# The fifth stream's first low-rank product in four column groups, with a new order of pieces

## The edit

1. The fifth stream's product writes the four groups of channels to four column groups of the array, each into 32 partitions of its own, instead of adding them up in one. ScalarE copies this 128 x 256 block to SBUF, and one more product with a constant 0/1 matrix (`fold`, 128 x 32) adds the four. The tanh comes behind that, in a PSUM tile of its own (`w1g`). The block lies in the buffer of the first norm's statistics.
2. The order of pieces in a step is new on TensorE, ScalarE and VectorE, with the rings' lists.
3. Three buffers (`v_m`, `rz`, `d_in`) were zeroed by GpSimd behind its third weight load; ScalarE now writes the zeros behind the first norm (of `d_in` the first columns alone), by copies with a scale of 0. The tanh of the gate moves from the start of ScalarE's work to that place too; VectorE waits for all five of the first small loads instead of three.

```diff
                 for k in range(KT):
-                    last = mm(t[0:DM, TC:2 * TC], w1[:, k, P:], lm[:, k, :], start=k == 0, stop=k == KT - 1)
+                    last = mm(t[DM * k:DM * k + DM, TC:2 * TC], w1[:, k, P:], lm[:, k, :], start=True, stop=True, skip_group_check=True)
                 a_ring.fill(last, it, "w1")
+
+            def lora_sum(it):
+                pe.wait_ge(*a_ring.empty_at(it, "w1"))
+                t = opened(a_ring, it, "w1g")
+                a_ring.fill(mm(t[0:DM, 0:TC], fold[:], quarters, start=True, stop=True), it, "w1g")
...
                 f(th, t[:, 0:TC], ACT.Tanh)
-                a_ring.empty(f(thg[0:DM, :], t[0:DM, TC:2 * TC], ACT.Tanh), it, "w1")
+                a_ring.empty(f(quarters, t[:, TC:2 * TC], ACT.Copy), it, "w1")
+
+            def lora_sum(it):
+                a_ring.empty(f(thg[0:DM, :], filled(a_ring, it, "w1g")[0:DM, 0:TC], ACT.Tanh), it, "w1g")
...
-            act.wait_ge(start_loaded, 16 * 5)
-            f(gate[:, 1:2], gate[:, 0:1], ACT.Tanh).then_inc(gate_ready, 1)
...
-            for n in ("s1", "sq", "s2", "xa"):
+            for n in ("s1", "sq", "s2"):
                 norm_a(0, n)
+            act.wait_ge(start_loaded, 16 * 5)
+            norm_a(0, "xa")
+
+            def cleared(t):
+                f(t, ones[:, 0:1].broadcast_to((P, t.shape[1])), ACT.Copy, scale=0.0).then_inc(zeroed, 1)
+
+            f(gate[:, 1:2], gate[:, 0:1], ACT.Tanh).then_inc(gate_ready, 1)
+            cleared(part_of("v_m"))
+            cleared(part_of("rz"))
+            f(d_in[:, :, :, 0:1], ones[:, 0:64].rearrange("p (k j o) -> p k j o", k=2, o=1), ACT.Copy, scale=0.0).then_inc(zeroed, 1)
...
-            dve.wait_ge(start_loaded, 16 * 3)
+            dve.wait_ge(start_loaded, 16 * 5)
...
-                if turn == NSLOT:
-                    nc.gpsimd.memset(part_of("v_m"), 0.0).then_inc(zeroed, 1)
-                    nc.gpsimd.memset(part_of("rz"), 0.0).then_inc(zeroed, 1)
-                    nc.gpsimd.memset(part_of("d_in"), 0.0).then_inc(zeroed, 1)
```

More of the change, by code:

```diff
@@ L109 @@
 A_TILES = [("s1", "act"), ("m1", "dve"), ("s2", "act"), ("i1", "dve"), ("w1", "act"), ("w2w0", "dve"), ("w2v0", "dve"), ("w2k0", "dve"),
[L110 to L114, removed]
+           ("w2w1", "dve"), ("w2v1", "dve"), ("w2k1", "dve"), ("w1g", "act"), ("v0", "act"), ("td1", "act"), ("td2_0", "act"), ("td2_1",
+           "act"), ("v1", "act"), ("w2r0", "dve"), ("w2g0", "dve"), ("w2r1", "dve"), ("w2g1", "dve"), ("k0", "act"), ("k1", "act"), ("r0",
+           "act"), ("r1", "act"), ("g0", "act"), ("g1", "act")]
+B_TILES = [("P0a", "dve"), ("P0b", "dve"), ("P1", "dve"), ("P2a", "dve"), ("P2b", "dve"), ("VT0", "act"), ("VT1", "act"), ("KT0", "act"),
+           ("KT1", "act"), ("P4a", "dve"), ("P4b", "dve"), ("P4c", "dve"), ("P4d", "dve"), ("U00", "act"), ("U01", "act"), ("U02", "act"),
            ("U03", "act"), ("U10", "act"), ("U11", "act"), ("U12", "act"), ("U13", "act"), ("N0", "act"), ("N1", "act")]
 O_TILES = [("O0", "dve"), ("O1", "dve")]
-C_TILES = [(2, "fr0", "act"), (2, "fk0", "act"), (2, "fr1", "act"), (1, "wo0", "dve"), (2, "fk1", "act"), (1, "wo1", "dve"), (1, "s1",
-           "act"), (2, "fv0", "dve"), (2, "fv1", "dve"), (1, "m1", "dve"), (1, "s2", "act"), (1, "i1", "dve")]
+C_TILES = [(2, "fr0", "act"), (2, "fr1", "act"), (2, "fk0", "act"), (1, "wo0", "dve"), (1, "wo1", "dve"), (2, "fk1", "act"), (2, "fv0",
+           "dve"), (2, "fv1", "dve"), (1, "s1", "act"), (1, "m1", "dve"), (1, "s2", "act"), (1, "i1", "dve")]
 A_DVE = ["rc", "sx", "lm", "mix_w", "mix_v", "mix_k", "mix_r", "mix_g"]
@@ L125 @@
             "o2b", "o4a", "o4b", "o4c", "o4d"]
-STATE_ACT = ["d0", "s0", "rz", "carry0", "t0", "t1", "d1", "s1", "carry1", "t2", "t3", "sq0", "std0", "sq1", "std1"]
-STATE_DVE = ["scan0", "b00", "b01", "b10", "b11", "scan1", "sum0", "mean0", "b20", "b21", "var0", "b30", "b31", "rc0", "norm0", "sum1",
-             "mean1", "var1", "og0", "rc1", "norm1", "og1"]
+STATE_ACT = ["d0", "s0", "rz", "carry0", "t0", "t1", "d1", "s1", "carry1", "t2", "sq0", "t3", "std0", "sq1", "std1"]
+STATE_DVE = ["scan0", "b00", "b01", "b10", "b11", "scan1", "sum0", "mean0", "b20", "b21", "var0", "b30", "b31", "sum1", "mean1", "rc0",
+             "norm0", "var1", "rc1", "norm1", "og0", "og1"]
 C_DVE = ["rc", "sx", "mixr", "mixk"]
@@ L262, in build @@
         pick = sb("pick", [P, B, P])
+        fold = sb("fold", [P, DM])
         eps = sb("eps", [P, 1])
@@ L304, in build @@
         st_a, std_a = part_of("st_a"), part_of("std_a")
+        quarters = st_a
         th, thg, tdh = part_of("th"), part_of("thg"), part_of("tdh")
@@ L678, in lora_two @@
             def lora_two(it, n):
+                if n == 0:
+                    pe.wait_ge(*a_ring.empty_at(it, "w1g"))
                 rows = slice(DM * ROWS_OF["r"], DM * ROWS_OF["r"] + DM)
@@ L921, in _ @@
                     feed(e, "fr", 0)
+                    feed(e, "fr", 1)
+                if s == ITS:
+                    batch_tile(0, "k00")
+                    batch_tile(0, "k01")
                 if 0 < n and has_n:
                     norm_a(n, "s1")
[L924 to L927, removed]
                 if has_b:
@@ L932, in _ @@
                     norm_a(n, "m1")
+                if has_e:
+                    feed(e, "fk", 0)
+                if 0 < n and has_n:
+                    norm_a(n, "s2")
                 if has_b:
@@ L935, in _ @@
                     products(b, "P2a")
[L936 to L941, removed]
                     products(b, "P2b")
                 if 0 < n and has_n:
-                    norm_a(n, "s2")
+                    norm_a(n, "i1")
                 if has_c:
                     out_product(c, 0)
[L947 to L950, removed]
+                if has_b:
+                    values_by_token(b)
                 if has_c:
@@ L953, in _ @@
                 if has_b:
+                    keys_by_token(b)
                     products(b, "P4a")
@@ L960, in _ @@
                     products(b, "P4d")
-                    keys_by_token(b)
                 if has_n:
@@ L965, in _ @@
                     updates(b, 0, 0)
[L966 to L970, removed]
+                if has_e:
+                    feed(e, "fk", 1)
                 if has_n:
@@ L980, in _ @@
                 if has_n:
-                    decay_in(n)
+                    lora_sum(n)
                 if has_e:
                     feed(e, "fv", 1)
+                if has_b:
+                    own_outputs(b, 0)
+                    updates(b, 1, 0)
+                if has_c:
+                    norm_c(c, "s1")
+                if s == ITS:
+                    batch_tile(0, "v0")
+                if has_n:
+                    stream(n, "v", 0)
+                    decay_in(n)
+                if has_b:
+                    outputs(b, 0, 0)
                 if has_n:
                     decay_out(n)
[L986 to L989, removed]
                 if has_c:
@@ L994, in _ @@
                 if has_b:
-                    outputs(b, 0, 0)
+                    outputs(b, 0, 1)
+                if has_n:
+                    stream(n, "v", 1)
+                if has_b:
+                    updates(b, 1, 1)
                 if has_n:
                     lora_two(n, 0)
-                    stream(n, "v", 1)
                 if has_b:
-                    outputs(b, 0, 1)
-                    updates(b, 1, 1)
+                    outputs(b, 1, 0)
+                    outputs(b, 1, 1)
+                if has_n:
+                    lora_two(n, 1)
                 if has_c:
@@ L1006, in _ @@
                 if has_n:
[L1007 to L1011, removed]
                     stream(n, "k", 0)
                     stream(n, "k", 1)
+                    stream(n, "r", 0)
                 if has_b:
                     own_outputs(b, 1)
-                if has_n:
-                    stream(n, "r", 0)
+                    outputs(b, 2, 0)
+                    outputs(b, 2, 1)
                 if has_c:
@@ L1022, in _ @@
                     batch_tile(0, "v4")
-                if has_b:
-                    outputs(b, 2, 0)
-                    outputs(b, 2, 1)
                 if has_n:
@@ L1032, in _ @@
                     batch_tile(0, "var")
+                if has_n:
+                    stream(n, "g", 0)
                 if has_b:
@@ L1035, in _ @@
                 if has_n:
-                    stream(n, "g", 0)
                     stream(n, "g", 1)
@@ L1311, in _ @@
                     feed(e, "fr", 0)
-                if has_b:
-                    by_token(b, "VT0", v_t)
-                    by_token(b, "VT1", v_t)
                 if 0 < n and has_n:
                     norm_a(n, "s1")
[L1317 to L1321, removed]
                 if has_e:
@@ L1327, in _ @@
                 if 0 < n and has_n:
-                    norm_a(n, "xa")
-                if has_e:
-                    feed(e, "fk", 1)
```

(136 more changed lines are left out.)

## The computation

```python
sx  = token_shift(xa) - xa                                   # xa = layer norm of x
xxx = tanh((xa + sx * maa_x) @ maa_w1).reshape(b, l, 5, 32)  # first low-rank product, five streams
xxx = einsum('blfd,fde->blfe', xxx, maa_w2)                  # second low-rank product
xk, xw, xv, xr, xg = xa + sx * (maa_stack + xxx)             # five mixtures
w = exp(-exp(time_decay + tanh(xw @ td_w1) @ td_w2))         # decay
r, k, v, g = xr @ Wr.T, xk @ Wk.T, xv @ Wv.T, silu(xg @ Wg.T)
out = recurrence(r, k, v, w, u)                              # 32 heads of 16
x1  = x + groupnorm(out) * g @ Wo.T
x   = x1 + sigmoid(xr2 @ Wfr.T) * (relu(xk2 @ Wfk.T)**2 @ Wfv.T)
```

## The kernel as it stood

| | |
|---|---|
| median of the runs | 3427.61 us |
| profiled execution, its own time | 3429.59 us |
| its span | 3427.8 us |
| granted TensorE clock, mean | 0.983 |
| PE busy | 3237.9 us (94%) |
| DVE busy | 2647.3 us (77%) |
| ACT busy | 1881.6 us (55%) |
| POOL busy | 233.3 us (7%) |

### Profiler output for the unedited kernel

The page is one execution under the profiler, slowest core; times in us unless marked ns, Lnnn a source line. Parts: engine busy times, 40 slices in busy tenths (PEclk is TensorE's granted clock), DMA queues, the critical chain, the costliest instruction groups (busy, mean ns, idle before and its releaser), DMA issues.

```text
span 3427.8 us, 77273 instructions
## 1 busy us (share of the span) xinstructions
PE 3237.9 (94%) x33008; PEld 2413.7 (70%) x33008; DVE 2647.3 (77%) x3721; ACT 1881.6 (55%) x3107; POOL 233.3 (7%) x460
## 2 busy tenths in 40 slices
PE   5889999999999999999999999998799899998998
PEld 4567777777777777777777777776566566665666
DVE  3888888988888888888888888886447566566566
ACT  2455555655555556555555565554345656556555
POOL 1000000000000000000000000000011010010110
PEclk9899999999999999999999999999899999999999
DMA  3123233233332332333323323324234223133221
GB/s 111 57 74 112 101 109 122 94 125 109 111 113 99 110 122 94 110 124 112 112 105 105 121 95 110 110 106 148 71 98 113 50 66 110 38 87 101 57 67 52
DMA packets 91923, 336.80 MB, mean 98 GB/s; under 512 B 16704, under 2 KB 37824, under 8 KB 65600
## 3 DMA queue, kind: packets, MB, share of 16 engines
q0 software_dynamic: 39936, 234.91, 20.9%
q1 hardware_dynamic: 51216, 93.68, 8.6%
q10 hardware_dynamic: 432, 3.28, 0.2%
HBM read 252.11 MB, written 16.78 MB: 78 GB/s over the span
## 4 chain that ended last, share of the span: by engine, by line
PE 61%; DVE 28%; ACT 7%; issue 3%; DMA 0%; SPq 0%; ACTq 0%; DVEq 0%
PE psum L719 25%; DVE rw L1624 7%; DVE rw L1607 6%; PE psum L728 5%; DVE rw L1506 5%; PE psum L894 5%; PE psum L912 4%; PE psum L864 3%; PE psum L854 3%; PE psum L884 3%; DVE rw L1512 3%; ACT rw L1201 2%; DVE psum L1714 2%; PE psum L674 2%; PE psum L869 2%
## 5 line engine op out<-in xcount | busy, mean ns | idle before, releaser
L719 PE MATMUL psum<-rw 128*128 128x256 f32 x6144 | 1408.4, 385 | 21.6 <-ACT rw L1142 9.3
L719 PEld LDWEIGHTS psum<-rw 128*128 128x128 f32 x6144 | 1151.7, 191 | 225.9 <-issue 56.3
L1624 DVE TENSOR_TENSOR rw<-rw 128x2048 f32<-128x2048 f32 x192 | 432.6, 2284 | 3.7 <-ACT rw L1201 2.5
L1714 DVE CUSTOM_DVE_ANT_0 psum<-psum,mem 128x1024 f32<-128x1024 f32 x256 | 313.5, 1225 | 85.5 <-PE psum L884 85.2
L1275 ACT ACTIVATE rest<-psum,mem 128x1024 f32<-128x1024 f32 x256 | 285.0, 1113 | 80.1 <-DVE mem L1714 78.5
L1506 DVE SCALAR_TENSOR_TENSOR rw<-psum,rw 128x256 f32<-128x256 f32 x480 | 196.7, 477 | 102.4 <-PE psum L674 50.7
L894 PE MATMUL psum<-ident,rest 128*128 128x128 f32 x2048 | 271.0, 276 | 0.2 <-ACT mem L1268 0.2
L894 PEld LDWEIGHTS psum<-ident,rest 128*128 128x128 f32 x2048 | 236.6, 142 | 38.7 <-issue 13.3
L1901 POOL DMA_DIRECT2D rw<-big_dram x192 | 101.5, 529 | 2369.0 <-PE psum L719 2357.3
L884 PE MATMUL psum<-side 128*128 128x512 f32 x512 | 212.3, 496 | 23.0 <-ACT rest L1275 20.7
L1268 ACT ACTIVATE mem<-psum 128x512 f32<-128x512 f32 x256 | 151.9, 594 | 146.4 <-PE psum L894 146.4
(11 more groups left out here) (151 smaller groups left out, 4539.6 us busy)
## 6 DMA issues: line engine op xcount, KB each, us to landing
rw<-big_dram POOLq DMA_DIRECT2D x192, 1024.0 KB, 5.1
side<-mem POOLq DMA_DIRECT2D x256, 128.0 KB, 4.1
rw<-xs_dram SPq DMA_DIRECT2D x32, 512.0 KB, 3.3
side<-mem SPq DMA_DIRECT2D x256, 64.0 KB, 2.0
rw<-rw SPq DMA_DIRECT2D x192, 64.0 KB, 1.9
xs_dram<-rw SPq DMA_DIRECT2D x24, 512.0 KB, 2.6
rw<-x_dram SPq DMA_DIRECT2D x16, 512.0 KB, 3.5
mem<-xs_dram SPq DMA_DIRECT2D x16, 512.0 KB, 4.4
```

The source lines that it names most:

```text
L719: last = mm(t[:, o * TC:(o + 1) * TC], big[:, k, P * m:P * m + P], src[:, k, 0:TC], start=k == 0, stop=k == KT - 1, skip_group_check=True)
L1624: state_dve.inc(tt(s_bd[:, half, :, :].rearrange("p c (h j) -> p c h j", h=4), own, place, ALU.mult), it, f"b{k}{half}")
L1714: maxima.inc(nc.vector.tensor_tensor_reduce(t, t, mbias.rearrange("p (a s) -> p a s", a=2), 1.0, 3.4e38, ALU.add, ALU.min, accum_out=mx[:, ...
```

## Timing with the edit

New time over old: 0.9816, so faster.

| | before | after |
|---|---|---|
| median of 5 runs | 3427.61 us | 3363.41 us (3359.69 to 3364.49) |
| ratio | | 0.9816, 95% interval 0.9801 to 0.983 |
| profiled execution, its own time | 3429.59 us | 3359.69 us |
| its span | 3427.8 us | 3358.0 us |
| PE busy | 3237.9 us | 3205.9 us |

The kernel became 64 us (1.8%) faster. 3400 us were predicted, with 3374 as the lower bound; the direction was right and the size was not.

A forecast was written before the change was run, and what follows sets the result against it. The prediction took TensorE to bound the recurrent part and summed 3427.6 - 20 (product) - 5 (order) - 2 (start) = 3400 us. It expected between 3374 and 3422 us, with a chance of 0.74 for faster by over 0.5%.

The forecast's parts named there:

- The bound: Recurrent part: TensorE bounds it, busy 783.33 of 800 us, so work it no longer does comes off the time.
- The product: Fifth stream's product on TensorE: 1.84 - 0.57 - 0.43 = 0.84 us saved in a unit, 20 us over 24 units.
- The order: New order in the recurrent part: some short TensorE waits go, new waits eat most of the gain; 5 us saved.
- the ceiling: Recurrent part: the order gains at most TensorE's idle time, 16.7 us in 800, about 49 us over 28 slices.
- The feared place: Scan in front of the mixture of v: leaves TensorE little to spare, so new waits eat most of the order's gain.
- The start: Kernel start: ScalarE no longer waits for the gate's load and 1.28 us table ahead of the first norm; 2 us saved.
- the zeroing: Kernel start: the zeroing fits ScalarE's idle time while the first mixture is made; no time of its own given.
- The other side: Scan ahead of v's mixture: TensorE waits 2 us more in each of 24 units, 3449 us; chance of slower 0.09.

## Afterwards

### Why the prediction named the direction and missed the size

**The bound: right.** The prediction said that TensorE bounds the recurrent part. In 800 us of full steps it was busy for 783.33 us before and for 796.28 us after, and a step became shorter by about what TensorE no longer did or waited for.

**The product: the right mechanism, in a sum too small for the old order.** Predicted were 1.84 us for four accumulated products, less 0.57 us in four column groups, less 0.43 us for the sum: 0.84 us a unit, 20 us in all. Measured were 0.57 and 0.55 us, so 0.72 us of TensorE's time. With the product alone changed, a step still lost 1.27 us and the kernel took 3398.74 us for 3426.09, 27 us less: 0.46 us of the sum's 0.55 ran in time that TensorE had spent waiting for ScalarE. On top of the new order, which leaves little such time, the product brought 96.52 - 95.70 = 0.82 us a step, close to the 0.84 us of the forecast. The Trainium skill, "TensorE: Matmul & The Clock Gate", section "Part 3: Packing small matmuls — row/col tiling", says that products in different column groups run at the same time, and gives 2.38 times for three of them; by the trace here it was 1.84 / 0.57 = 3.2 times for four.

**The order: wrong, and this is the step that failed.** The prediction set the ceiling at TensorE's idle time, about 49 us over the recurrent part (50 us by the 28 slices that it names). It then took 5 us, since the scan in front of the mixture of v "leaves TensorE little to spare" and new waits would eat most of the gain. No row stood behind that. With the old product kept and the order (and the start) new, the kernel took 3385.75 us for 3426.09: 40 us less, eight times the forecast. An undisturbed step fell from 97.77 to 96.52 us. With the whole change TensorE's idle time in 800 us fell from 16.7 to 3.7 us, so the new waits ate little. The feared place was tried: with the mixture of v put ahead of the scan again, the kernel took 3360.82 us and the step stayed at 95.70 us. In the new order the mixture is ready 1.8 us before its product begins.

**The ceiling itself was too low.** It takes the rate of idle time in full steps, 16.7 us in 800, for the whole recurrent part. Up to the first score of the attention TensorE was idle for 132 us before: 64 us ahead of unit 3's low-rank product, 39 us in the 20 full steps and 29 us behind unit 23's.

**The main cause of the 64 us** is that TensorE, which bounds the recurrent part, waits less and has less to do. The new order gave about 40 us, by taking waits of 0.3 to 0.5 us out of each full step and by a shorter run in and out. The new product gave 22 us more on top of it (3385.75 to 3363.41 us), by running four products side by side. Alone the product gave 27 us, because its sum could hide in waits that the order removes.

**The ends of the recurrent part: not in the sum.** Of the 62.7 us that the trace gained before the attention's scores, only 39.9 came from the 20 full steps. Ahead of unit 3 it gained 11.3 us, behind unit 23's low-rank products 11.5 us; with about 2.8 us of work that the new order books in the other row, these are 8.5 and 14.3 us. The order with the old product gave 6.0 and 8.0 us there, the product alone 3.5 and 1.1 us. Behind unit 23 a good part goes with TensorE's clock: it stood at 1.2 GHz for 44.4 us before, 44.4 us with the product alone, 30.7 us with the order alone and 27.3 us with both, while its idle time fell from 29.4 to 24.0 us. Whether the order works there by its own shorter waits or mostly through the clock that they keep up wasn't taken apart. Ahead of unit 3 the clock had no part: it was low for 54.6 us before and after.

**The start: at most 0.7 us of the 2 us.** Predicted were 2 us for freeing the first norm from the gate's load and the table's 1.28 us. The first low-rank product did begin 3.1 us earlier, yet with the old start put back the kernel took 3363.66 us against 3363.41, and unit 3's low-rank product began 0.7 us later: the first steps took the rest back. That the zeroing would fit ScalarE's idle time wasn't tried by itself.

**The other side** (a wait of 2 us more in each unit, 3449 us) didn't come. That such a trap exists was shown by moving two pieces: with the feed-forward product taken from between the two low-rank groups and the outputs' transposes put there, the kernel took 3520.14 us, against 3421.19 us of the kernel before.

What stays open: which single moves of the order carry its 1.25 us a step. The orders on VectorE and ScalarE weren't tried apart from TensorE's either. The keys' transposes don't carry it (3364.14 us with them put back; one wait of 0.5 us is traded for another), and neither does the scan's place.

### What to carry to other kernels

Where one engine is busy 98% of the time, a new order can still take most of its remaining waits: here 13 of 16.7 us in 800. An estimate that gives most of that back needs a row that names the new wait and how close it is. Two changes that each remove time from the same engine don't simply add: work that is put ahead of a wait is free only as long as the wait is there. Steps at the ends of a pipeline, with fewer units in flight, deserve a term of their own, and so does the clock there. And when a span is cut at marks, count what the new order moves across a mark before the rows are compared.

### What the runs showed of the hardware

The first records of the four products in column groups begin within 20 ns of each other in the trace, and the four take 0.57 us; accumulated in one group they begin one after the other and take 1.84 us.

A wait on TensorE costs more than its length once the clock falls. After 3.46 us of idle time the granted clock went from 1.00 to 0.50 (2.4 to 1.2 GHz), and a step was 5.6 to 8.4 us longer than in the kernel after. A wait of 2.08 us for a DMA came with the same in the kernel after:

```profile
1462.43 1.15 PE L779 MATMUL psum<-rw 32*32 32x128 f32 x64 [2.08 <-DMA rw<-rw]
1463.51 0.64 PE L614 MATMUL psum<-rw,ones 128*32 128x256 f32 x8
1464.08 5.41 PE L729 MATMUL psum<-rw 128*128 128x256 f32 x16
```

Between 1464 and 1468 us the granted clock was 0.58 and 0.57. The projection took 5.41 us for 3.72, and that step 99.54 us for 95.70, 3.84 us for a wait of 2.08. But the length of the wait doesn't settle it. The kernel before has a wait as long, and its clock stayed at 1.00:

```profile
930.68 0.42 PE L793 MATMUL psum<-rw 128*32 128x128 f32 x8 [2.00 <-issue]
```

```profile
931.00:934.00 3.00, 3.00 (x18) 2.63 (x15) 2.97 (x3) 0.71 (x2) 0.00 (x0) 1.00 0.02 5
```

That step took 99.32 us for 97.77, 1.55 us more. In the kernel with the product alone changed a wait of 1.83 us was enough for 3.4 us at half clock behind it, and that step took 99.79 us for 96.50. What decides between the two outcomes isn't shown. The waits of 0.3 to 0.5 us that the change removed left the projections behind them at full speed (3.69 us).
